# Fused 1024-column operations on h, and a new slice table, in a mixture-of-experts kernel

**Profile.** How to read it: one execution, slowest core, us unless ns; L and a number is a source line. 1 busy time by engine, 2 the same in 40 slices (tenths; PEclk the granted TensorE clock), 3 DMA queues, 4 the chain that set the end, 5 groups by cost and what they waited for, 6 DMA issues and landing times.

```text
span 2199.2 us, 27465 instructions
## 1 busy us (share of the span) xinstructions
PE 2173.5 (99%) x9528; PEld 1789.7 (81%) x9528; DVE 1442.0 (66%) x2358; ACT 1185.4 (54%) x2190; POOL 0.2 (0%) x4
## 2 busy tenths in 40 slices
PE   9989999999999999999999999999999999999998
PEld 6778888888888888888888888888888888888887
DVE  8767656666666656665766666665676666665555
ACT  6555555555555555555555555555555455555454
POOL 0000000000000000000000000000000000000000
PEclk9999999999999999999999999999999999999999
DMA  5344743465335733474445624473247434572200
GB/s 213 137 167 167 302 173 153 174 253 227 150 147 187 294 131 115 170 266 188 170 174 216 264 117 176 158 286 161 107 181 270 192 152 181 200 273 95 98 29 39
DMA packets 65643, 393.20 MB, mean 179 GB/s; under 512 B 7456, under 2 KB 7456, under 8 KB 52640
## 3 DMA queue, kind: packets, MB, share of 16 engines
q1 hardware_dynamic: 65360, 390.92, 46.5%
q10 hardware_dynamic: 144, 0.52, 0.1%
HBM read 263.49 MB, written 130.02 MB: 179 GB/s over the span
## 4 chain that ended last, share of the span: by engine, by line
PE 93%; DVE 4%; DMA 1%; issue 1%; ACT 1%; SPq 0%; DVEq 0%; ACTq 0%
PE gu_ps L310 20%; PE gu_ps L311 20%; PE gu_ps L312 20%; PE down_ps L319 11%; PE down_ps L320 11%; PE down_ps L321 11%; DVE work L550 1%; DMA stage<-w 1%; DVE out_acc L559 1%; DMA xop<-x_copy 0%; DVE split L474 0%; SPq L205 0%; DVE h L622 0%; DVE h L620 0%; DVE u L614 0%
## 5 line engine op out<-in xcount | busy, mean ns | idle before, releaser
L310 PE MATMUL gu_ps<-xop,w_hi 128*128 128x512 f32 x2016 | 787.8, 391 | 13.9 <-DVE u L601 10.5
L312 PE MATMUL gu_ps<-xop,w_hi 128*128 128x512 f32 x2016 | 785.4, 390 | 0.0
L311 PE MATMUL gu_ps<-xop,w_lo 128*128 128x512 f32 x2016 | 785.3, 390 | 0.0
L601 DVE TENSOR_TENSOR u<-p_sb,gu_ps 128x512 f32<-128x512 f32 x288 | 197.9, 687 | 662.6 <-PE gu_ps L312 662.3
L467 ACT ACTIVATE h<-gu_ps 128x512 f32<-128x512 f32 x288 | 172.3, 598 | 557.4 <-PE gu_ps L312 557.4
L310 PEld LDWEIGHTS gu_ps<-xop,w_hi 128*128 128x128 f32 x2016 | 378.8, 188 | 101.0 <-DVE u L601 13.5
L319 PE MATMUL down_ps<-h_hi,w_hi 128*128 128x512 f32 x1152 | 449.4, 390 | 3.7 <-DVE work L550 3.7
L320 PE MATMUL down_ps<-h_hi,w_lo 128*128 128x512 f32 x1152 | 448.5, 389 | 0.0
L321 PE MATMUL down_ps<-h_lo,w_hi 128*128 128x512 f32 x1152 | 448.3, 389 | 0.0
L312 PEld LDWEIGHTS gu_ps<-xop,w_hi 128*128 128x128 f32 x2016 | 378.9, 188 | 79.2
L311 PEld LDWEIGHTS gu_ps<-xop,w_lo 128*128 128x128 f32 x2016 | 379.0, 188 | 77.4
(11 more groups left out here) (32 smaller groups left out, 690.6 us busy)
## 6 DMA issues: line engine op xcount, KB each, us to landing
xop<-x_scratch SPq DMA_DIRECT2D x32, 3584.0 KB, 12.9
w_scratch<-split SPq DMA_DIRECT2D x128, 576.0 KB, 3.1
w_hi<-w_scratch SPq DMA_DIRECT2D x64, 576.0 KB, 4.9
w_lo<-w_scratch SPq DMA_DIRECT2D x64, 576.0 KB, 6.0
acc_scratch<-out_acc SPq DMA_DIRECT2D x32, 1024.0 KB, 4.6
out_acc<-acc_scratch SPq DMA_DIRECT2D x32, 1024.0 KB
stage<-w SPq DMA_DIRECT2D x72, 384.0 KB, 5.6
x_scratch<-xop SPq DMA_DIRECT2D x4, 3584.0 KB, 11.0
```

The source lines that it names most:

```text
L310: nc.tensor.matmul(out, w_hi[:, s, c], xop[:, x, b, 0], start=first, stop=False, skip_group_check=True)
L311: nc.tensor.matmul(out, w_lo[:, s, c], xop[:, x, b, 0], start=False, stop=False, skip_group_check=True)
L312: return nc.tensor.matmul(out, w_hi[:, s, c], xop[:, x, b, 1], start=False, stop=True, skip_group_check=True)
L601: nc.vector.tensor_tensor(u2[:, n % 2], p7_sb[:], gu_ps[:, BY, :], ALU.add).then_inc(u2_done, 1)
```

**Timings so far.**

| what | value |
|---|---|
| median of three runs | 2202.17 us |
| the profiled execution: its own time, its span | 2201.03 us, 2199.2 us |
| TensorE matmuls busy | 2173.5 us (99%), x9528 |
| VectorE busy, ScalarE busy | 1442.0 us (66%), 1185.4 us (54%) |
| mean granted TensorE clock | 0.997 |
| steady stretch, 200 to 400 us | 879 matmuls in 200 us |
| TensorE's waits at L310 for VectorE's u of L601 | 10.5 us in 4 waits, the longest 5.7 us |
| TensorE's waits at L319 for VectorE's work of L550 | 3.7 us in 8 waits, the longest 0.5 us |
| chain of waits, the longest DMA pieces | `xop<-x_copy` 10.51 us at 76.98 us, `stage<-w` 11.29 us at 144.32 us |

**Reference program.**

```python
g = einsum('bsd,edf->ebsf', h, Wg)
u = einsum('bsd,edf->ebsf', h, Wu)
expert_outs = einsum('ebsf,efd->ebsd', silu(g) * u, Wd)       # 8 experts, D = 256, F = 1024
expert_output = einsum('be,ebsd->bsd', gating_probs, expert_outs)
shared = einsum('bsf,fd->bsd', silu(h @ Sg) * (h @ Su), Sd)
return h + (1 - sg) * expert_output + sg * shared             # 64 x 64 = 4096 tokens, float32
```

**Modification.**

`u` and `h` of both tiles lie in one tensor each, `[P, 2, 2, TB]` (parity of the unit, tile, columns). The product with silu, the rounding and the rest are each one operation of 1024 columns, with one semaphore each. The rest stands behind the second `u`. The scaling of the second tile stands directly behind the accumulation of the first; before, it opened VectorE's work of the next unit. The slices of weight preparation, and the steps of the token operands, have new places. The loads of the token copy are issued ahead of `store_x`, which moves from the first to the third unit of a group. The rounding of one slice waits for the rests of the slice before it.

```diff
-        SUM_STEPS = (((T3, T1), (), (), (), (T2,), (T4,), (), ()), ((T3,), (), (), (T1,), (T2,), (T4,), (), ()))
+        SUM_STEPS = (((), (), (T3,), (T1,), (), (T2,), (T4,), ()), ((), (), (T3,), (T1,), (T2,), (T4,), (), ()))
...
+        PREP_STEPS = ((0, 1, 2), (3, 4, 5), (6, 7, 8), (8, 9, 10), (11, 12, 13), (14, 15, 16), (16, 17, 18), (19, 20, 21))
         def prep_units(k):
             e, s = divmod(k, NF)
-            first = (e - 1) * NP * NF + NF + 3 * s
-            return first, first + 1, first + 2
+            return [(e - 1) * NP * NF + NF + r for r in PREP_STEPS[s]]
...
-                if 1 <= g < NP and f == 0:
+                if 1 <= g < NP - 1 and f == 0:
+                    load_whole(g + 1)
+                if 1 <= g < NP and f == 2:
                     store_x(g)
-                    if g + 1 < NP:
-                        load_whole(g + 1)
...
             def down_wait(t, m):
-                pe.wait_ge(hlo_done[t], m + 1)
+                pe.wait_ge(hlo_done, m + 1)
...
-            def round_h(t, m):
-                h = (h1, h2)[t]
-                act.wait_ge(h_done[t], m + 1)
+            def round_h(m):
+                act.wait_ge(h_done, m + 1)
                 if m >= 2:
-                    act.wait_ge(d_done[t], m - 1)
-                nc.scalar.copy(h_hi[:, m % 2, t], h[:, m % 2]).then_inc(hhi_done[t], 1)
+                    act.wait_ge(d_done[0], m - 1)
+                    act.wait_ge(d_done[1], m - 1)
+                nc.scalar.copy(h_hi[:, m % 2], h[:, m % 2]).then_inc(hhi_done, 1)
...
-            def rest_h(t, m):
-                h = (h1, h2)[t]
-                dve.wait_ge(hhi_done[t], m + 1)
-                minus(h_lo[:, m % 2, t], h[:, m % 2], h_hi[:, m % 2, t].bitcast(F32), hlo_done[t])
+            def rest_h(m):
+                dve.wait_ge(hhi_done, m + 1)
+                minus(h_lo[:, m % 2], h[:, m % 2], h_hi[:, m % 2].bitcast(F32), hlo_done)
...
-                if n >= 3 and (n - 3) % NF == NF - 1:
-                    scale(1, n - 3)
...
                 if n >= 2 and (n - 2) % NF == NF - 1:
                     scale(0, n - 2)
+                if n < NU:
+                    dve.wait_ge(p_done[4], n + 1)
+                    nc.vector.tensor_tensor(u[:, n % 2, 0], p7_sb[:], gu_ps[:, BZ, :], ALU.add).then_inc(u1_done, 1)
                 if 1 <= n <= NU:
-                    rest_h(0, n - 1)
-                if n < NU:
-                    dve.wait_ge(p_done[4], n + 1)
-                    if n > 0:
-                        dve.wait_ge(h_done[0], n)
-                    nc.vector.tensor_tensor(u1[:], p7_sb[:], gu_ps[:, BZ, :], ALU.add).then_inc(u1_done, 1)
-                if 1 <= n <= NU:
-                    rest_h(1, n - 1)
+                    rest_h(n - 1)
                 if n < NU:
                     dve.wait_ge(s1_done, n + 1)
+                    dve.wait_ge(s2_done, n + 1)
                     dve.wait_ge(u1_done, n + 1)
-                    nc.vector.tensor_tensor(h1[:, n % 2], u1[:], h1[:, n % 2], ALU.mult).then_inc(h_done[0], 1)
-                    dve.wait_ge(s2_done, n + 1)
-                    nc.vector.tensor_tensor(h2[:, n % 2], u2[:, n % 2], h2[:, n % 2], ALU.mult).then_inc(h_done[1], 1)
+                    nc.vector.tensor_tensor(h[:, n % 2], u[:, n % 2], h[:, n % 2], ALU.mult).then_inc(h_done, 1)
                 if n >= 2 and (n - 2) % NF == NF - 1:
                     accumulate(0, n - 2)
+                    scale(1, n - 2)
                 if n >= 3 and (n - 3) % NF == NF - 1:
                     accumulate(1, n - 3)
```

More of the change, by code:

```diff
@@ L71, in moe_program @@
         p7_sb = sb("p7_sb", [P, TB])
[L72 to L75, removed]
+        u = sb("u", [P, 2, 2, TB])
+        h = sb("h", [P, 2, 2, TB])
         h_hi = sb("h_hi", [P, 2, 2, TB], F32R)
@@ L125, in moe_program @@
         u2_done = sem("u2_done")
-        h_done = [sem(f"h_done{t}") for t in range(2)]
-        hhi_done = [sem(f"hhi_done{t}") for t in range(2)]
-        hlo_done = [sem(f"hlo_done{t}") for t in range(2)]
+        h_done = sem("h_done")
+        hhi_done = sem("hhi_done")
+        hlo_done = sem("hlo_done")
         scaled_done = [sem(f"scaled_done{t}") for t in range(2)]
@@ L158, in moe_program @@
         SUM_ORDER = (T3, T1, T2, T4)
-        HI_ORDER = (T3, T1, T2, B11, T4, B21, B22)
-        LO_ORDER = (T3, T1, T2, T4, B11, B21, B22)
-        SUM_STEPS = (((T3, T1), (), (), (), (T2,), (T4,), (), ()), ((T3,), (), (), (T1,), (T2,), (T4,), (), ()))
-        HI_STEPS = (((), (T3,), (T1,), (), (), (T2, B11), (T4, B21), (B22,)),
-                    ((), (T3,), (), (), (T1,), (T2, B11), (T4, B21), (B22,)))
-        LO_STEPS = (((), (), (T3,), (T1,), (), (), (T2, T4, B11), (B21, B22)),
+        SUM_STEPS = (((), (), (T3,), (T1,), (), (T2,), (T4,), ()), ((), (), (T3,), (T1,), (T2,), (T4,), (), ()))
+        HI_STEPS = (((), (), (), (T3,), (T1,), (B11,), (T2, B21, B22), (T4,)),
+                    ((), (), (), (T3,), (T1,), (T2, B11), (T4, B21), (B22,)))
+        LO_STEPS = (((), (), (), (), (T3,), (T1,), (T2, B11, B21), (T4, B22)),
                     ((), (), (), (T3,), (T1,), (T2,), (T4, B11), (B21, B22)))
@@ L170, in hi_count @@
         def hi_count(g, o):
-            return NX * g + (HI_ORDER if g else HI_FIRST).index(o) + 1
+            order = sum(HI_STEPS[g > 1], ()) if g else HI_FIRST
+            return NX * g + order.index(o) + 1
         def lo_count(g, o):
-            return NX * g + (LO_ORDER if g else LO_FIRST).index(o) + 1
+            order = sum(LO_STEPS[g > 1], ()) if g else LO_FIRST
+            return NX * g + order.index(o) + 1
+        PREP_STEPS = ((0, 1, 2), (3, 4, 5), (6, 7, 8), (8, 9, 10), (11, 12, 13), (14, 15, 16), (16, 17, 18), (19, 20, 21))
         def prep_units(k):
             e, s = divmod(k, NF)
-            first = (e - 1) * NP * NF + NF + 3 * s
-            return first, first + 1, first + 2
+            return [(e - 1) * NP * NF + NF + r for r in PREP_STEPS[s]]
         prepared = {}
@@ L269, in _ @@
                 if n == 2:
-                    for g in range(2, NP):
-                        for t in range(2):
-                            sp.dma_start(x_copy[g - 2, t], x_dram[2 * g + t]).then_inc(tokens_copied, 16)
-                if 1 <= g < NP and f == 0:
+                    for j in range(2 * (NP - 2)):
+                        sp.dma_start(x_copy[j // 2, j % 2], x_dram[j + 4]).then_inc(tokens_copied, 16)
+                if 1 <= g < NP - 1 and f == 0:
+                    load_whole(g + 1)
+                if 1 <= g < NP and f == 2:
                     store_x(g)
-                    if g + 1 < NP:
-                        load_whole(g + 1)
                 if ("sum", n + 1) in prepared:
@@ L393, in hi_raws @@
                         act.wait_ge(split_hi_stored, 16 * (k - NF))
+                        act.wait_ge(wlo_dve, lo_dve(k - 1))
                     nc.scalar.copy(split[:, 0, RAWS], stage[:, k % 2, RAWS]).then_inc(whi_done, 1)
@@ L451, in _ @@
                         hi_raws(1)
-                        hi_sums(1)
                 if m >= 0:
-                    round_h(0, m)
-                    round_h(1, m)
+                    round_h(m)
                 if n < NU:
@@ L458, in _ @@
                     if n >= 2:
-                        act.wait_ge(hlo_done[0], n - 1)
-                    nc.scalar.activation(h1[:, n % 2], gu_ps[:, BX, :], ACT.Silu).then_inc(s1_done, 1)
+                        act.wait_ge(hlo_done, n - 1)
+                    nc.scalar.activation(h[:, n % 2, 0], gu_ps[:, BX, :], ACT.Silu).then_inc(s1_done, 1)
+                    if n == 0:
+                        hi_sums(1)
                     if ("hi", n) in prepared:
@@ L465, in _ @@
                     if n >= 2:
-                        act.wait_ge(hlo_done[1], n - 1)
-                    nc.scalar.activation(h2[:, n % 2], gu_ps[:, BY, :], ACT.Silu).then_inc(s2_done, 1)
+                        act.wait_ge(hlo_done, n - 1)
+                    nc.scalar.activation(h[:, n % 2, 1], gu_ps[:, BY, :], ACT.Silu).then_inc(s2_done, 1)
                     if g + 1 < NP:
@@ L584, in _ @@
                 lo_token(0, o)
-            for n in range(NU + LAG + 2):
+            for n in range(NU + LAG + 1):
                 g, f = divmod(n, NF)
                 last_of = n % NF == NF - 1
-                if n >= 3 and (n - 3) % NF == NF - 1:
-                    scale(1, n - 3)
                 if 0 < n < NF - 1:
@@ L599, in _ @@
                     if n >= 2:
-                        dve.wait_ge(h_done[1], n - 1)
-                    nc.vector.tensor_tensor(u2[:, n % 2], p7_sb[:], gu_ps[:, BY, :], ALU.add).then_inc(u2_done, 1)
+                        dve.wait_ge(h_done, n - 1)
+                    nc.vector.tensor_tensor(u[:, n % 2, 1], p7_sb[:], gu_ps[:, BY, :], ALU.add).then_inc(u2_done, 1)
                 if n == 0:
@@ L629, in _ @@
                     lo_raws(prepared["lo", n])
-                if n == NF - 2:
```

(1 more changed line is left out.)

**Forecast.** TensorE bounds the kernel, so only its waits count, not VectorE or ScalarE work saved. 2202 - 12 (early stalls) - 5 (expert changes) + 20 (closings) + 1 (denser token steps) = 2206 us, range 2194 to 2215.

**Effect.** The edit cost 0.53% of the run time.

| what | before | after the change |
|---|---|---|
| median | 2201.39 us | 2212.99 us (2212.55 to 2213.74, 5 runs) |
| ratio, 95% interval | | 1.0053 [1.0039, 1.0067] |
| span of the profiled execution | 2199.2 us | 2211.2 us |
| VectorE busy, ScalarE busy | 1442.0 us, 1185.4 us | 1420.4 us, 1159.5 us |

Slower by 11.6 us, or 0.53%, although VectorE has 21.6 us less to do and ScalarE 25.9 us less. 2206 us was forecast, with a range up to 2215 us.

The account below looks back on a forecast made before the run.

Parts of the forecast that it names:

- the fused rest behind both sums: At 35 group closings the first down product waits for the whole rest of h; 17 to 20 us lost.
- The inner steps of that term: Closing unit: rest ends 1422.4, TensorE starts 0.14 to 0.22 us later, wanted 1422.07; 0.5 to 0.6 us lost.
- The late scaling where one expert's weights follow another's: At 8 expert changes the second tile's late scaling holds the down product; moving it ahead gives 5 us back.
- The early stalls: Between 60 and 200 us about 14 us are lost to late token and weight loads; 12 us back.
- denser token steps: In the first groups the token steps stand closer together; may cost 1 us.
- The strongest way to the other side: At closings the 1024-column rest ends sooner, release met: about 2187 us, halfway 2195; faster by over 0.2% had chance 0.25.

**Why the prediction was right in its direction and range, and 7 us short.**

The change fuses the product with silu, the rounding and the rest of `h` (what is left of it after rounding) of two token tiles into operations of 1024 columns, moves them, and moves loads, stores and preparation. The forecast was 2206 us from about 2202, made of 17 us saved and 21 us added. The kernel took 2212.99 us against 2201.39 (ratio 1.0053).

**The main cause is the fused rest behind both sums, and it was named and sized nearly rightly.** Once in eight units VectorE also scales a group's down product; this unit, the closing unit, comes 35 times while TensorE still has work. The prediction said that there the fused rest, standing behind the scaling and both sums that form `u`, ends too late for the down product, and set 20 us down for it. With the rest moved ahead of one sum and nothing else, the kernel took 2192.59 us, 20.4 us less; with only the rest taken apart into two halves 2193.51 us, 19.5 us less, though VectorE then is busy for 1440.3 us instead of 1420.4. The count of matmuls over 1600 us gives 0.52 us a closing, 18.2 us for all. The remainder of the 20.4 us is not broken down.

The inner steps of that term were less exact than their result. The rest ends 3.55 us after the first sum starts, reckoned 3.54. The down product then starts only 0.05 us after it, where 0.14 to 0.22 us was reckoned, so it is 0.40 us late and not 0.5 to 0.6. Its first matmul takes 0.11 us longer than usual, which was not reckoned and makes up for it. And 0.5 to 0.6 us times 35 is 17.5 to 21 us, where 17 to 20 was written.

**The late scaling where one expert's weights follow another's**: 5 us were to be saved at eight such places. TensorE's waits for it are gone, and the matmul counts give 0.7 us each, 5.4 us.

**The early stalls**: TensorE had two before the change, 3.3 and 5.7 us long, and 12 us were to come back between 60 and 200 us. 43 more matmuls ran there, 9.7 us, and two closings of 0.52 us lie within, so about 10.8 us. The reason given was too simple. It named later token steps and a load that no longer queues behind the store. With the old queue order and the new steps, only the first stall stayed away; a new one came at 153 us, since ScalarE had to wait for another store in the same queue, and the kernel took 2213.46 us. So the steps alone do not cure the second stall. What the queue's order does without the steps was not run. The 1 us set down for denser token steps was not measured by itself.

**The step that failed is one the sum did not have.** The prediction followed the store of the token operands only where it came out of the way of the token loads, and not to where it went. In the fourth group it now stands behind a 3.5 MB load and right ahead of a 384 KB load of raw weights, which lands 22.3 us after its issue. VectorE stands 7.46 us before it, TensorE 6.8 us, and then runs at a lower granted clock (0.91 over 200 to 240 us): 39 matmuls fewer, 8.8 us. With the store of that group alone put back the time was 2205.34 us, 7.7 us less.

**The tail** was not in the sum either. In the last unit nothing hides the chain of silu, product, rounding and rest, and product, rounding and rest now each cover both tiles before the next begins. From the end of the last gate and up product to the end it takes 14.1 us (2197.07 to 2211.2), before 12.2 us (2187.01 to 2199.2): 1.9 us.

The terms as measured: 18.2 for closings, 8.8 for the new stall and 1.9 for the tail, less 10.8 and 5.4 for what was saved and 1.4 for six matmuls more in the first 60 us, which was not forecast. That makes 11.3 us, against 12.0 us between the two spans. The 8.8 us hold one closing lost and one expert change saved, which nearly cancel.

The range held by its width. The two terms left out come to 10.7 us, while its upper end lay 9 us above the forecast. The measured time stays inside by 2 us because other terms came out lower than set down, the closings by 1.8 us and the start by 1.4. So the range held in part by luck.

The chances stood at 0.44 for slower and 0.56 for the other two together, which is little for a loss that the rows already showed. The strongest way to the other side, a release that is met after all, is what the kernel with the rest moved ahead does (2192.59 us). There it still carries the stall near 207 us; without that too it took 2186.05 us, where the prediction had reckoned 2187.

The width of the operations by itself hardly matters. A fused rest takes 1.22 us, the pair 1.29 us. The Trainium skill ("VectorE: DVE Perf Modes", the section "The TRN2 errata — SBUF-src ops pay a fixed extra latency per instruction") has (N + 151) / 0.96 ns for a float32 addition of two tensors. Worked out from it, an estimate, that is 1.224 us for 1024 columns and 0.691 us for 512. The rows agree: medians of 1220 and 1225 ns for the fused rest and product, 685 to 692 ns for those of 512 columns. Two in a row overlap (a sum at 1425.86 and the rest behind it at 1426.45 start 0.59 us apart), which is why the pair takes 1.29 us and fusing it saves only 0.07. All of the change without the fusion took 2189.83 us: the fusion as it was placed costs 23.2 us, and in its better place 2.8 us (2192.59 against 2189.83), of which the longer tail is 1.9 (14.1 us with it, 12.3 without).

**What to carry to other kernels.**

Where one engine is the limit, price a fused operation by when its first consumer gets its data, not by the busy time saved, and reckon it for the fullest unit of the period, not for the ordinary one. When a large transfer moves within a queue, list what stands behind it in its new place, and who works in order behind that. Try each part of a mend alone: half of it may only bring the next wait of the same queue to light.

**What the runs showed of the hardware.**

A small transfer issued behind large ones on the one queue waits for them: 384 KB took 5.4 us in the median, 22.3 us behind a load and a store of 3.5 MB each, and 16.3 us behind that load alone, with the store issued 8 us earlier. A wait of TensorE costs more than its own length when the granted clock falls after it. Behind the 6.8 us wait the granted clock was 0.50 from 231 to 236 us, and the matmuls came 0.43 us apart, at the 1.2 GHz level, instead of 0.23 us at 2.4 GHz; wait and clock together cost 8.8 us. And the wait that a row prints can be short of the loss: 0.24 us printed at a closing, 0.52 us by the count of matmuls.
